# A gated delta-rule recurrence split into two chains on VectorE, and a residual moved from TensorE to GpSimd

**Profile.** One profiled execution on the slowest core, in us unless ns is written; L12 is line 12 of the kernel. 1 busy time (PEld: TensorE's weight loads), 2 busy tenths in 40 slices (PEclk: granted clock), 3 DMA queues, 4 the chain that ended last, 5 costly groups with the idle time before them and its releaser, 6 DMA issues.

```text
span 825.7 us, 12664 instructions
## 1 busy us (share of the span) xinstructions
PE 747.5 (91%) x3453; PEld 531.0 (64%) x3453; DVE 740.5 (90%) x1396; ACT 593.8 (72%) x1363; POOL 624.6 (76%) x624
## 2 busy tenths in 40 slices
PE   4879888598999999999999999987689999999998
PEld 2444443476778888778887778864346666666665
DVE  5989899899999999999999999999678889899887
ACT  7878776688877887877887877878466556766731
POOL 3767789796866886769687569667779778989883
PEclk9999999899999999999999999999799999999999
DMA  6678655500514205134160160320432221211001
GB/s 161 202 242 255 210 206 181 143 14 22 133 38 101 78 24 116 38 86 93 38 140 1 38 140 26 102 85 13 132 102 93 62 65 52 78 52 39 0 27 39
DMA packets 136069, 75.71 MB, mean 92 GB/s; under 512 B 74827, under 2 KB 118861, under 8 KB 136013
## 3 DMA queue, kind: packets, MB, share of 16 engines
q1 hardware_dynamic: 134956, 74.58, 32.5%
q10 hardware_dynamic: 1056, 0.52, 0.2%
HBM read 39.86 MB, written 33.55 MB: 89 GB/s over the span
## 4 chain that ended last, share of the span: by engine, by line
DVE 52%; PE 24%; issue 3%; POOL 1%; ACT 1%; DVEq 0%; POOLq 0%; ACTq 0%; SPq 0%
DVE r_rec L1239 12%; DVE r_kw L1242 11%; DVE r_gain L1247 11%; DVE r_pg L1233 11%; PE f_ps L2360 7%; PE f_ps L2361 6%; DVE r_rec L1252 6%; PE f_ps L2337 4%; PE r_rec L2395 1%; PE r_rec L2389 1%; PE r_rec L2379 1%; PE f_ps L2368 1%; DVE l_qs L1287 1%; PE f_ps L2328 1%; PE r_rec L2377 1%
## 5 line engine op out<-in xcount | busy, mean ns | idle before, releaser
L1607 POOL TENSOR_TENSOR l_kv<-l_qkv 128x1024 f32<-128x1024 f32 x64 | 124.7, 1953 | 24.3 <-PE f_ps L2361 22.5
L1484 POOL TENSOR_TENSOR f_hl<-f_h,f_hh 128x512 fp32r<-128x512 f32 x64 | 82.5, 1302 | 63.6 <-ACT f_hh L1867 63.5
L2222 PE MATMUL f_ps<-f_hh,w_hi 128*128 128x512 f32 x256 | 101.2, 395 | 0.4 <-ACT f_b L1856 0.4
L1239 DVE TENSOR_REDUCE r_rec<-r_pg 128x64 f32<-128x576 f32 x128 | 97.4, 761 | 4.6 <-ACT r_pg L1821 0.3
L2222 PE MATMUL f_ps<-f_gh,w_hi 128*128 128x512 f32 x256 | 99.9, 390 | 1.3 <-POOL f_gl L1484 1.2
L1287 DVE TENSOR_TENSOR l_qs<-f_ps,l_qd 128x1024 f32<-128x1024 f32 x64 | 78.1, 1221 | 25.2 <-PE f_ps L2361 18.7
L1492 POOL TENSOR_TENSOR f_g<-f_a,f_b 128x512 f32<-128x512 f32 x64 | 81.8, 1288 | 24.3 <-ACT f_b L1856 24.1
L1247 DVE TENSOR_REDUCE r_gain<-r_kw 128x128 f32<-128x512 f32 x128 | 87.8, 686 | 4.4
L1484 POOL TENSOR_TENSOR f_gl<-f_g,f_gh 128x512 fp32r<-128x512 f32 x64 | 82.2, 1296 | 6.4 <-ACT f_gh L1862 6.4
L1294 DVE TENSOR_REDUCE l_o_in<-l_qs 128x128 f32<-128x1024 f32 x64 | 77.2, 1211 | 0.5
L2360 PE MATMUL f_ps<-l_kv,tri 128*128 128x512 f32 x128 | 70.0, 630 | 6.2 <-DVE l_qs L1287 5.2
(11 more groups left out here) (228 smaller groups left out, 2094.3 us busy)
## 6 DMA issues: line engine op xcount, KB each, us to landing
scratch_xnT<-p_xnT SPq DMA_DIRECT2D x16, 256.0 KB, 2.1
scratch_K<-p_kout SPq DMA_DIRECT2D x16, 256.0 KB, 2.4
scratch_fac<-p_fac SPq DMA_DIRECT2D x16, 256.0 KB, 2.0
scratch_R<-p_rr SPq DMA_DIRECT2D x16, 256.0 KB, 3.0
scratch_P<-p_pp SPq DMA_DIRECT2D x16, 256.0 KB, 2.3
first_x<-scratch_xnT SPq DMA_DIRECT2D x16, 256.0 KB, 2.8
first_xt<-in_L_attn_x_dram SPq DMA_DIRECT2D x16, 256.0 KB, 3.0
scratch_W<-r_w SPq DMA_DIRECT2D x16, 256.0 KB, 4.1
```

Source lines behind the costliest of these rows:

```text
L1239: dve.tensor_reduce(w, pg[q][:, at, :, :, :], AX.X, ALU.add).then_inc(w_ok, 1)
L1484: pool.tensor_tensor(lower, full, upper.bitcast(F32), ALU.subtract).then_inc(done, 1)
L1607: pool.tensor_tensor(dst, k, v, ALU.mult).then_inc(kv_ok, 1)
L2222: nc.tensor.matmul(bank, c.w_hi[:, weights[k], :], upper[k], start=k == 0, stop=False)
```

**Timings so far.**

| what | value |
|---|---|
| median of 3 runs | 825.81 us (822.2 to 828.02) |
| span of the profiled execution | 825.7 us |
| busy in the span: TensorE, VectorE | 747.5 us (91%), 740.5 us (90%) |
| busy in the span: ScalarE, GpSimd | 593.8 us (72%), 624.6 us (76%) |
| busy from 300 to 400 us: TensorE, VectorE | 95.70 us, 94.71 us |
| busy from 300 to 400 us: ScalarE, GpSimd | 80.41 us, 76.19 us |
| mean of one: products L1233, sums L1239 | 692 ns, 761 ns |
| mean of one: products L1242, sums L1247, update L1252 | 691 ns, 686 ns, 359 ns |
| chain that ended last: VectorE, TensorE | 52%, 24% of the span |

**Computes.**

```
xn = layernorm(x)
# first layer: gated delta rule, and a feed-forward through 512 hidden units
k = q = rmsnorm(xn by heads) * k_norm_w
v = -(xn @ W.T);  lam = sigmoid(lam_logit);  beta = -(tanh(eta_raw) * (1 - lam) / 8)
for each token:  S = lam * S;  err = v_t - k_t S;  S = S + beta * k_t (x) err;  o_t = q_t S
x = x + layernorm(xn @ W.T + o) + ffn(xn)
#   ffn: silu(w1 xn) * (w2 xn) -> gelu(h1 .) -> gelu(h2 .) -> w3
# second layer: linear attention with decay, and a low-rank feed-forward
xn = layernorm(x)
x = x + attn(xn) + (xn @ W.T + b + (xn @ V_r) @ C.T)
```

**Change tried.** The five steps of a block are issued for group 0 and then for group 1, each with its own semaphore count: ten instructions of half the size, in the order products 0, products 1, sums 0, sums 1, and so on. In `output` the identity matmul of each of the four token tiles and the wait for x go; a new GpSimd instruction per slot, `add_x`, adds x to the copied result, and the store waits for it. GpSimd's order gets `add_x` between the input's lower part and the hidden units' lower parts of each slot, and three more of them around the start of the second layer. ScalarE's waits on the recurrence count in twos. (A semaphore of the set-up on GpSimd is merged with another.)

```diff
+    VK = DH * DH
+
+    def place(blk):
+
+        b = blk % BSEG
+        return (blk // BSEG) % 2, b, b % PH, (b // PH) % 2
+
+    def states_before(g, blk):
+
+        return G * blk + g if blk > 0 else 1
+
+    def states_after(blk):
+
+        return G * blk + 1
...
         def store_y(q, more=True):
-            sp.wait_ge(y_ok, q.count(1, 3))
+            sp.wait_ge(yx_ok, q.count(1, 1))
...
+        def of_group(g, ap):
+            return ap[:, g * VK:g * VK + VK]
+
+        def products1(g, blk):
+            u, b, at, q = place(blk)
+            if b == 0:
+                if blk > 0:
+                    dve.wait_ge(laid, blk // BSEG + 1)
+                elif g == 1:
+                    dve.wait_ge(p_begun, 1)
+            if blk == 1:
+                dve.wait_ge(laid, 1)
+            dve.wait_ge(s_ok, states_before(g, blk))
+            dve.tensor_tensor(pg[q][:, at, :, :, 0:DH].rearrange("p (v g) i k -> p v g i k", g=G)[:, :, g, :, :],
+                              of_group(g, state[q]).rearrange("p (v k) -> p v k", k=DH).unsqueeze(2).to_broadcast([P, DH, BLK, DH]),
+                              tok_p[u][:, g, b * BLK:b * BLK + BLK, :].unsqueeze(1).to_broadcast([P, DH, BLK, DH]),
+                              ALU.mult).then_inc(m1_ok, 1)
+
+        def w_here(g, blk):
+            u, b, at, q = place(blk)
+            return w_of[q].rearrange("p (v g) t -> p v g t", g=G)[:, :, g, at * BLK:at * BLK + BLK]
+
+        def sums1(g, blk):
+            u, b, at, q = place(blk)
+            dve.wait_ge(m1_ok, G * blk + g + 1)
+            if at == 0 and g == 0:
+                dve.wait_ge(r_laid, blk // PH + 1)
+            dve.tensor_reduce(w_here(g, blk), pg[q][:, at, :, :, :].rearrange("p (v g) i k -> p v g i k", g=G)[:, :, g, :, :],
+                              AX.X, ALU.add).then_inc(w_ok, 1)
+
+        def products2(g, blk):
+            u, b, at, q = place(blk)
+            dve.wait_ge(w_ok, G * blk + g + 1)
+            dve.tensor_tensor(of_group(g, kw).rearrange("p (v k) i -> p v k i", k=DH),
+                              w_here(g, blk).unsqueeze(2).to_broadcast([P, DH, DH, BLK]),
+                              blk_k[u][:, g, b, :, :].unsqueeze(1).to_broadcast([P, DH, DH, BLK]), ALU.mult).then_inc(m2_ok, 1)
+
+        def sums2(g, blk):
+            dve.wait_ge(m2_ok, G * blk + g + 1)
+            dve.tensor_reduce(of_group(g, gain), of_group(g, kw), AX.X, ALU.add).then_inc(gain_ok, 1)
+
+        def update(g, blk):
+            u, b, at, q = place(blk)
+            after = ((b + 1) // PH) % 2
+            dve.wait_ge(gain_ok, G * blk + g + 1)
+            if at == PH - 1 and g == 0:
+                dve.wait_ge(w_saved, blk // PH + 1)
+            dve.scalar_tensor_tensor(out=of_group(g, state[after]), in0=of_group(g, state[q]), scalar=c.lam4[:, :],
+                                     in1=of_group(g, gain), op0=ALU.mult, op1=ALU.add).then_inc(s_ok, 1)
 
         dve.memset(state[0], 0.0).then_inc(s_ok, 1)
+        for blk in range(NSEG * BSEG):
+            for g in range(G):
+                products1(g, blk)
+            for g in range(G):
+                sums1(g, blk)
+            for g in range(G):
+                products2(g, blk)
+            for g in range(G):
+                sums2(g, blk)
+            for g in range(G):
+                update(g, blk)
...
+        def add_x(q):
+            pool.wait_ge(y_ok, q.count(1, 3))
+            pool.wait_ge(xt_in, q.count(16, 16))
+            pool.tensor_tensor(y_t[:, :, :], y_t[:, :, :], x_t[:, :, :], ALU.add).then_inc(yx_ok, 1)
...
+            if n >= 2:
+                add_x(Slot(n - 2))
...
         gates(last)
+        add_x(last.back(2))
         hidden_rest(last, 0)
         outputs(0)
...
         residual(0)
+        add_x(last.back(1))
         inverse2(0)
         inverse1(1)
         weighted(1)
         residual(1)
         outputs(2)
+        add_x(last)
         outer(0, 0)
...
-                act.wait_ge(w_ok, PH * (phase - 1))
+                act.wait_ge(w_ok, G * PH * (phase - 1))
...
             pe.wait_ge(e_ok, q.count(NB, 3 * NB))
-            pe.wait_ge(xt_in, q.count(16, 16))
             nc.tensor.matmul(y_at[:, :], c.one_rows[:, :], c.ob_rows[:, :, :].rearrange("p t d -> p (t d)"), start=True, stop=False)
             for t in range(NT):
                 tokens = slice(t * P, t * P + P)
-                nc.tensor.matmul(y_at[:, tokens], c.ident[:, :], x_t[:, t, :], start=False, stop=False)
                 for k in range(NB):
                     ins = nc.tensor.matmul(y_at[:, tokens], e_f[:, k, tokens], c.w3[:, k, :], start=False,
                                            stop=t == NT - 1 and k == NB - 1)
```

More of the change, by code:

```diff
@@ L208, in prepare @@
         ws_tr, ws_ok, exps, decays_ok = sem("ws_tr"), sem("ws_ok"), sem("exps"), sem("decays_ok")
-        ones_in, chain_ok, factors_ok = sem("ones_in"), sem("chain_ok"), sem("factors_ok")
+        ones_in, factors_ok = sem("ones_in"), sem("factors_ok")
         tr_done, hi_done, lo_done, w3_done = sem("tr"), sem("hi"), sem("lo"), sem("w3")
@@ L419, in _ @@
                                    base=DH - 1, pattern=[[DH, H], [0, DH]], channel_multiplier=-1).then_inc(const_done, 1)
-                links = [0]
+                links = [5]
                 def link(ins):
                     links[0] += 1
-                    ins.then_inc(chain_ok, 1)
-                    pool.wait_ge(chain_ok, links[0])
+                    ins.then_inc(pool_chain, 1)
+                    pool.wait_ge(pool_chain, links[0])
                 def head_factors():
@@ L924, in recur_and_second_layer @@
     hh_ok, hl_ok = sem("f_hh_ok"), sem("f_hl_ok")
-    e_ok, y_ok, y_out = sem("f_e_ok"), sem("f_y_ok"), sem("f_y_out")
+    e_ok, y_ok, yx_ok, y_out = sem("f_e_ok"), sem("f_y_ok"), sem("f_yx_ok"), sem("f_y_out")
     HW = DH * DH * H // 2
@@ L1053, in load_after @@
         def load_after(seg, u):
-            sp.wait_ge(s_ok, seg * BSEG + (BSEG + 1))
+            sp.wait_ge(s_ok, states_after(seg * BSEG + BSEG))
             load(seg + 2, u)
@@ L1205, in vector @@
     def vector(dve):
[L1206 to L1213, removed]
-        dve.memset(state[0], 0.0).then_inc(s_ok, 1)
[L1216 to L1253, removed]
@@ L1830, in save_w @@
                 act.wait_ge(w_out[u], 16 * G * (seg // 2 + 1))
-            act.wait_ge(s_ok, PH * (phase + 1) + 1)
+            act.wait_ge(s_ok, states_after(PH * (phase + 1)))
             act.activation(seg_w[u][:, :, :, at * TPH:at * TPH + TPH].rearrange("p v g t -> p (v g) t"),
```

**Estimate beforehand.** VectorE's dependent recurrence chain was taken as the bound, TensorE close behind and the limit after the change. From 826 us, 28 us less in that stage and 2 us back gave 800 us, range 787 to 815.

**After the run.** The kernel now needs 1.5% less time.

The changed kernel takes 814.5 us (812.3 to 815.8, four runs) where the kernel before took 824.0 us beside it (822.2 to 828.0, four runs). The ratio on record is 0.9848, with an interval of 0.9816 to 0.9880: 12.5 us less. The two medians are only 9.5 us apart; over 19 later runs the kernel before had a median of 826.7 us, 12.2 us above the changed kernel, which agrees with the ratio. 800 us had been forecast.

The account below looks back on a forecast made before the run.

Parts of the forecast that it names:

- the forecast side: Whole kernel: faster by over 1%, chance 0.84; within 1% 0.08, slower by over 1% 0.08.
- a gain of 26 us: Whole kernel: 826 us less 28 us in the recurrence stage, plus 2 us at the second layer's start, gives 800 us.
- The block on VectorE: Recurrence on VectorE: ten overlapping halves take 3.05 us a block instead of 3.36, 40 us less over 128 blocks.
- The feared case: Recurrence on VectorE: halves do not overlap, a block takes 4.4 us, kernel 955 us; slower by over 1% had chance 0.08.
- TensorE as the limit: Recurrence stage after the change: TensorE becomes the limit, just ahead of VectorE; 28 us expected from the stage.
- the size of TensorE's gain: Recurrence stage: wait (4.3%) and identity matmuls (3.7%) both gone could save 8%, 34 us; 28 us expected.
- TensorE's wait for ScalarE: TensorE in the recurrence: waits 12.9 us in 300 (4.3%) for ScalarE, which stands in order behind VectorE's results.
- The second layer's start: GpSimd at the second layer's start: three additions stand ahead of work that layer waits for, some 2 us back.

**Why the prediction was right, and which of its terms was not.**

The kernel became 12.5 us faster (ratio 0.9848, 0.9816 to 0.9880), on the forecast side. Its 814.5 us lie inside the forecast range of 787 to 815 us by half a microsecond, less than its own runs scatter (812.3 to 815.8): that the range held is luck, as a gain of 26 us had been expected.

**The main cause** of the gain is that two paths ran side by side through the recurrence, almost equally long, and the change shortened both; of its size, that TensorE's path became only 0.97 us a slot shorter. VectorE's 128 dependent blocks took 430 us without a gap; TensorE's feed-forward took 24.55 us a slot, about 417 us in all. With the two chains on VectorE alone the kernel took 824.1 us (ratio 0.9971), with x moved from TensorE to GpSimd alone 827.4 us (1.0013): 2.4 us and nothing, where both together give 12.5. From 250 to 350 us the chain of waits runs through TensorE and ScalarE in the first of these, without VectorE, and through VectorE alone in the second.

**The block on VectorE was right.** The forecast read from neighbours that do not depend on each other (a 512-element instruction followed after 0.60 us, a 128-element one after 0.20: 1.04 ns an element and 0.07 us an instruction) that ten halves would take 3.05 us a block instead of 3.36; they take 3.08. A pair of 256-element halves takes 0.66 us, 0.33 each: 0.27 at 1.04 ns an element and 0.06 more. The Trainium skill, Vector Engine (DVE) Microarchitecture Reference, section 5.2 Measured stream behaviour on trn2, states 1.0417 ns per column and about 75 ns per instruction after queue overlap; this trace agrees, with some 10 ns less. The feared case, in which the halves do not overlap, a block takes 4.4 us and the kernel 955 us (959 by its own terms), did not come. The recurrence was put at about 110 to 545 us; in the trace its blocks run from 150 to 581 us, which no term of the sum used.

**TensorE as the limit was right.** With half of the products with w3 left out of the changed kernel, it took 18 us less (ratio 0.9628), the slot went from 23.6 to 22.0 us, and VectorE's chain took over.

**The step that failed** is the size of TensorE's gain. The forecast added TensorE's wait for ScalarE (12.9 us in 300, 4.3%) to its identity matmuls (0.9 us of a slot, 3.7%), had both go, which "could lose 8%, 34 us", and took 28 us of it. Only the second went, and the recurrence ended 17.7 us earlier. Taking out the identity matmuls shortened a slot by 0.97 us: twelve slots take 282.9 us after the change and took 294.6 before it, from the first to the last of these starts:

```profile
208.84 0.62 ACT L1848 ACTIVATE f_xh<-first_x 128x512 fp32r<-128x512 f32 x1
...
503.43 0.62 ACT L1848 ACTIVATE f_xh<-first_x 128x512 fp32r<-128x512 f32 x1
```

Over the twelve slots that is 11.65 us. Ahead of them 4.3 us were there already: 0.9 at the first slot's start, and most of the rest where in the kernel before ScalarE twice waited for VectorE (1.74 and 1.31 us). Another 1.9 came behind. The last result of the feed-forward is copied 17.8 us earlier (566.23 to 548.40 us), and the second layer's first products with scores start 17.65 us earlier (581.19 to 563.54). TensorE's wait of 12.9 us in 300 stayed at 12.9, after the change and with the two chains on VectorE alone. The forecast took it for a wait on VectorE's results through ScalarE's order; but in those 300 us of the kernel before ScalarE had waited for VectorE only 2.6 us, in two waits:

```profile
ACT r_w L1832 <- DVE r_rec L1252: 2.6, 2, 1.3
```

What TensorE waits for stands in the chain of waits after the change, here at one turn of a slot:

```profile
475.16 0.69 ACT f_h L1904
475.85 0.58 ACT f_hh L1905
476.45 1.28 ACT L1890
477.74 0.70 ACT f_a L1890
478.48 0.50 PE f_ps L2260
```

ScalarE ends the last hidden units of a slot, loads a table (L1890 is that, 1.28 us) and computes the first silu of the next, and only then can TensorE go on. A faster VectorE changes nothing there. The Trainium skill, ScalarE: Activation LUTs, section What ACT_TABLE_LOAD costs, gives about 1283 ns for the load; the trace agrees. The section counts about 1380 ns of DRAIN besides; the trace differs, as the load begins 0.02 us behind the activation ahead of it and the silu 0.01 us behind the load.

**The second layer's start** was forecast to give back 2 us, for additions ahead of work it waits for. By the traces 2.5 us of the 17.65 are gone at the end (15.2 in the spans). With x added nowhere, though, the kernel took 8 us less than the changed one (ratio 0.9752). In the trace of the changed kernel 3.8 us are GpSimd's last addition, which stands before the outer products and waits for ScalarE's copy; TensorE waits 4.2 us in turn. Some 5 us more go with TensorE's clock, which was at or near half (0.53 and 0.50) from 560 to 570 us, where without additions it stayed full until 565 and fell to 0.80 and 0.86 behind: from the outer products to the second product with scores it took 22.2 us in the one and 17.3 in the other. Moving the last addition behind the first outer products brought the 3.8 us back in the trace, but the time was 814.1 us (0.9855); where GpSimd waits anyway it was 810.0 us (0.9812, 0.9780 to 0.9843). Neither is told apart from the changed kernel. That 8 us hang on the additions is measured; that their place is the cause is not shown, and why the clock falls stays open.

**What to carry to other kernels.**

An engine on the chain that ended last tells what bounds now, not what a faster engine would be worth: before pricing a gain, find the rate of the next engine by itself, and whether its waits lead back to what is being changed. When two paths are equally long, each half of a change can measure as next to nothing (2.4 us and none here) where both together do not (12.5 us), so test halves together as well as apart. Splitting a chain of dependent instructions into two independent ones can pay although it doubles their number, if the trace shows neighbours that overlap.

**What the runs showed of the hardware that was not expected.**

In two traces the granted clock of TensorE did not follow from its own order alone. At the start of the second layer, with x added nowhere in the first, three projections took 0.9 us each and the dummy matmuls 2.84. With the sixteen additions on GpSimd, the last of them where GpSimd waits anyway, the same instructions took 1.6 and 4.59, though TensorE had waited as long ahead of them (0.39 and 0.37, 1.51 and 1.51, 0.58 and 0.58 us). The second stretch lay 3.3 us later, and each is one execution, so that chance between executions is not excluded. Runs of the first kernel had a mean clock of 0.976 to 0.985, of the second 0.973 to 0.977.
